# A perceiver layer on one core: first weights' parts and rows ahead of the branch, the plan by a product, an earlier scale, a reordered last block and a regrouped end

**Profiler page.** The page is one execution under the profiler, slowest core; times in us unless marked ns, Lnnn a source line. Parts: engine busy times, 40 slices in busy tenths (PEclk is TensorE's granted clock), DMA queues, the critical chain, the costliest instruction groups (busy, mean ns, idle before and its releaser), DMA issues.

```text
span 1087.8 us, 22528 instructions
## 1 busy us (share of the span) xinstructions
PE 931.0 (86%) x7297; PEld 697.5 (64%) x7297; DVE 669.2 (62%) x1335; ACT 503.0 (46%) x1057; POOL 373.1 (34%) x500
## 2 busy tenths in 40 slices
PE   0898879898788888868879989998978999999995
PEld 0787757686667776657768878887754444444442
DVE  3587667766677766676266556766565447475543
ACT  2565445654455554535233233443445444556551
POOL 1354445444444444430012111221112334454533
PEclk9999999999999999979969999999988989999997
DMA  5532133221232322431355543443321202012011
GB/s 163 167 87 65 58 95 97 87 63 48 81 89 77 88 70 75 112 101 60 79 156 147 137 146 88 139 125 116 97 46 48 68 1 87 31 39 68 20 59 42
DMA packets 100608, 93.02 MB, mean 86 GB/s; under 512 B 45729, under 2 KB 62194, under 8 KB 100466
## 3 DMA queue, kind: packets, MB, share of 16 engines
q1 hardware_dynamic: 99856, 91.11, 28.9%
q10 hardware_dynamic: 578, 0.13, 0.1%
q0 software_dynamic: 32, 0.02, 0.0%
HBM read 74.37 MB, written 12.66 MB: 80 GB/s over the span
## 4 chain that ended last, share of the span: by engine, by line
PE 65%; DVE 14%; issue 10%; ACT 5%; ACTq 1%; DVEq 1%; POOL 1%; DMA 1%; SPq 1%; POOLq 0%
PE bank L245 44%; PE bank L1216 8%; PE bank L220 6%; PE bank L241 4%; DVE f L234 3%; DVE f L508 2%; ACT f L231 1%; DVEq L75 1%; ACTq L75 1%; PE bank L530 1%; ACT f L413 1%; DVE f L471 1%; DVE f L642 1%; DVE f L929 1%; PE bank L216 1%
## 5 line engine op out<-in xcount | busy, mean ns | idle before, releaser
L245 PE MATMUL bank<-f,f 128*128 128x256 f32 (+4 forms) x5032 | 635.4, 302 | 67.9 <-issue 26.3
L245 PEld LDWEIGHTS bank<-f,f 128*128 128x128 f32 (+3 forms) x5032 | 457.5, 162 | 195.7 <-issue 77.2
L220 PE MATMUL bank<-f,f 128*128 128x128 f32 x896 | 133.4, 280 | 60.1 <-DVE f L620 29.3
L234 DVE TENSOR_TENSOR f<-bank,f 128x512 fp32r<-128x512 f32 x211 | 140.7, 684 | 52.6 <-ACT f L231 50.6
L231 ACT ACTIVATE f<-bank 128x512 fp32r<-128x512 f32 x211 | 121.2, 592 | 85.6 <-PE bank L220 80.5
L220 PEld LDWEIGHTS bank<-f,f 128*128 128x128 f32 x896 | 103.6, 143 | 82.8 <-DVE f L620 31.1
L1194 POOL TENSOR_TENSOR f<-f,f 128x512 f32<-128x512 f32 x60 | 76.4, 1274 | 146.6 <-ACT f L1192 146.5
L1216 PE MATMUL bank<-f,f 128*128 128x512 f16 x512 | 124.9, 389 | 0.0
L1197 DVE SCALAR_TENSOR_TENSOR f<-bank,f,f 128x512 f16<-128x512 f32 x64 | 48.0, 750 | 107.0 <-ACT f L1184 73.5
L935 POOL TENSOR_TENSOR f<-f,f 128x512 f32<-128x512 f32 x32 | 33.4, 1045 | 182.8 <-DVE f L932 182.8
L469 POOL TENSOR_TENSOR f<-f,f 128x512 f32<-128x512 f32 x32 | 42.0, 1312 | 155.9 <-ACTq L75 133.2
(11 more groups left out here) (128 smaller groups left out, 989.0 us busy)
## 6 DMA issues: line engine op xcount, KB each, us to landing
f<-in_ctx_dram SPq DMA_DIRECT2D x71, 256.0 KB, 2.8
f<-x_scratch SPq DMA_DIRECT2D x64, 256.0 KB, 3.7
f<-in_x_dram SPq DMA_DIRECT2D x32, 256.0 KB, 3.2
x_scratch<-f SPq DMA_DIRECT2D x32, 256.0 KB, 2.1
f<-in_L_ffn_W_fc_dram SPq DMA_DIRECT2D x32, 256.0 KB, 2.8
f<-in_L_ffn_W_proj_dram SPq DMA_DIRECT2D x32, 256.0 KB, 3.5
f<-in_ktab_dram SPq DMA_DIRECT2D x71, 64.0 KB, 2.0
f<-f SPq DMA_DIRECT2D x64, 64.0 KB, 2.4
```

The lines of the kernel that those rows point to most:

```text
L220: f = lambda e, i=i, a=a: e.transpose(dst[:, i, :], a, ident[0:rows, 0:rows])
L234: return maybe("dve", lambda e: e.tensor_tensor(lo, src, hi.bitcast(F32), ALU.subtract), sem(name + "_lo"), waits, when)
L245: f = lambda e, i=i, a=a, b=b: e.matmul(dst, a, b, start=(first and i == 0), stop=(last and i == n - 1), skip_group_check=check)
```

**Starting point.**

| what | value |
|---|---|
| median of 3 runs | 1093.79 us (1090.33 to 1094.54) |
| the profiled execution | 1089.65 us |
| its span in the trace | 1087.8 us |
| PE busy | 931.0 us (86%) |
| DVE busy | 669.2 us (62%) |
| ACT busy | 503.0 us (46%) |
| POOL busy | 373.1 us (34%) |
| chain that ended last, by engine | PE 65%, DVE 14%, issue 10%, ACT 5% |

**Computes.**

```python
def _layernorm(v): return (v - mean(v)) / sqrt(var(v) + 1e-5)
def reference(x, ctx_1024, mask, rms_scale, q_w, kv_w, out_w, WQ, WK, WV, WO, W_fc, ln_w, ln_b, W_proj):
    # x (32, 64, 512), ctx_1024 (32, 1601, 512), mask (32, 1601), all float32 but the mask
    # cross attention: 4 query heads of 128, one key/value head
    xn, mn = rmsnorm(layernorm(x), rms_scale), rmsnorm(ctx_1024, rms_scale)
    q = rope(xn @ q_w, positions 1601..) * 128 ** -0.5
    k, v = rope(mn @ kv_w[0]), mn @ kv_w[1]
    probs = softmax(where(mask, q @ k.T, -2.38e38))
    x = x + (probs @ v) @ out_w
    # causal self attention: 16 heads of 32
    y = layernorm(x)
    x = x + softmax(causal((y @ WQ) @ (y @ WK).T / sqrt(32))) @ (y @ WV) @ WO
    # feed-forward, weights quantized to -1, 0, 1 by the mean of their magnitudes
    h = gelu(layernorm(x) @ quant(W_fc).T)                      # 512 -> 2048
    x = x + (layernorm(h) * ln_w + ln_b) @ quant(W_proj).T      # 2048 -> 512
    return x
...
```

**Change tried.** The plan's six numbers for each sequence no longer go to memory and back: each is multiplied with a row of the identity, a product with a column of ones puts all on one partition, and DVE copies them out. The mask is loaded by SP; the gather of the kept mask and its transfers are issued by POOL. The first weights' high and low parts, the first rows' normalization, transposition and parts are made ahead of the branch. In the last self attention block (i = 15) the product with the values, the transposition and the output product come later in their slots or in later slots. The scale of the feed-forward weights (`s3_scale`) moves from slot H0 - 1 to B2 + 4, that is from the end of the self attention stage to near its beginning, and its small tiles move to the region of constants. At the end the last square isn't added by POOL but taken into the column sums by four more products; two tiles' work of the next-to-last step goes ahead of the sums; and two of the last four tiles have their correction by ACT and POOL.

```diff
+    P_ = lambda f: QA.op("pool", f, sem("p_pool"))
+    load = lambda dst, src, waits=(): QA.op("sp", lambda e: e.dma_start(dst, src), sem("p_mk"), waits, 16)
+    z = P_(lambda e: e.memset(mk[0:B, 0:128], 0))
+    load(mk[0:B, 128:NT * 128], mask[:, LAST:])
+    load(sq[0:B, :], seq)
+    t = load(mk[0:B, 0:LAST], mask[:, 0:LAST], [z])
+    P_(lambda e: e.memset(mk[0:B, NT * 128:], 0))
     P_(lambda e: e.memset(c0[0:B, 0:8], 0.0))
-    z = P_(lambda e: e.memset(c1[0:B, 0:8], 0.0))
+    P_(lambda e: e.memset(c1[0:B, 0:8], 0.0))
+    P_(lambda e: e.memset(one[0:B, :], 1.0))
     for k in range(FT):
         z = P_(lambda e, k=k: e.memset(tn[0:B, k:k + 1], float(k)))
-    tm = dma(tmask.rearrange("b t k -> b (t k)"), mk[0:B, :], [t, z])
+    D_ = lambda f, waits=(): QB.op("dve", f, sem("p_dve"), waits)
+    tm = QB.op("sp", lambda e: e.dma_start(tmask.rearrange("b t k -> b (t k)"), mk[0:B, :]), sem("p_tm"), [t, z], 16)
...
+    v = D_(lambda e: e.tensor_tensor(dg[0:B, :, :], pl[0:B, :].unsqueeze(1).to_broadcast([B, B, 6]),
+                                     ident[0:B, 0:B].unsqueeze(2).to_broadcast([B, B, 6]), ALU.mult), [v, t_id])
+    w = QB.op("pe", lambda e: e.matmul(bank[0:1, 0:6 * B], one[0:B, 0:1], dg[0:B, :, :].rearrange("p b k -> p (b k)"),
+                                       start=True, stop=True), sem("p_pe"), [v, z])
+    vp = D_(lambda e: e.tensor_tensor(pn[0:B, :], num[0:B, :], sq[0:B, :], ALU.add), [v1, t])
+    w = D_(lambda e: e.tensor_scalar(picked[0:1, :], bank[0:1, 0:6 * B], 1.0, None, ALU.mult), [w])
     fits = picked[0:1, :].rearrange("p (b k) -> p b k", b=B)[:, :, 4]
-    v = D_(lambda e: e.tensor_reduce(onepath[0:1, 0:1], fits, AX.X, ALU.min), [w, tm])
-    g = op("pool", lambda e: e.indirect_dma_start(
+    v = D_(lambda e: e.tensor_reduce(onepath[0:1, 0:1], fits, AX.X, ALU.min), [w])
+    wp = QB.op("pool", lambda e: e.dma_start(places, pn[0:B, :]), sem("p_pl"), [vp], 16)
+    wp = QB.op("pool", lambda e: e.dma_start(pi[:, :], places.rearrange("b (t a) -> (b t) a", a=1).bitcast(U32)),
+               sem("p_pl"), [wp], 16)
+    g = QB.op("pool", lambda e: e.indirect_dma_start(
         km[:, :], None, tmask.rearrange("b t k -> (b t) k"), bass.IndirectOffsetOnAxis(pi[:, 0:1], 0)),
         sem("p_rows"), [wp, tm], 16)
-    rows = dma(kmask.rearrange("b (t k) -> (b t) k", t=FT), km[:, :], [g])
+    rows = QB.op("pool", lambda e: e.dma_start(kmask.rearrange("b (t k) -> (b t) k", t=FT), km[:, :]),
+                 sem("p_km"), [g], 16)
     for eng in ("sp", "act", "pool", "pe", "dve"):
-        op(eng, lambda e: None, None, [v, w])
-    return Q, rows
+        QC.op(eng, lambda e: None, None, [v])
+    return (QA, QB, QC), rows, [sems[k].n if k in ("p_pool", "p_dve", "p_pe") else None for k in sems]
...
+    def op(eng, fn, s=None, waits=(), inc=1):
+
+        return side[0].op(eng, fn, sem("s_e" + eng) if s == "s_e" else s, waits, inc)
...
+    t_rms = dma0("act", rms1[:, :], rms.rearrange("(c p) -> p c", p=128), "s_e_rms", allow_slow_non_contiguous=True)
+    t_xq0 = dma0("act", xq[:, :], xf[0:128, :], "s_e_xq")
     for v in range(2):
-        t_wkv = dma0(wkv_t[:, :, v * 128:(v + 1) * 128],
-                    kvw[v, 0].rearrange("(c p) h -> p c h", p=128), "s_wkv")
-    t_rms = dma0(rms1[:, :], rms.rearrange("(c p) -> p c", p=128), "s_rms", allow_slow_non_contiguous=True)
-    t_xq0 = dma0(xq[:, :], xf[0:128, :], "s_xq")
+        t_wkv = dma0("sp", wkv_t[:, :, v * 128:(v + 1) * 128],
+                     kvw[v, 0].rearrange("(c p) h -> p c h", p=128), "s_e_wkv")
     for n in range(NH):
-        t_wq = dma0(wq_t[:, :, n * 128:(n + 1) * 128],
-                   qw[n].rearrange("(c p) h -> p c h", p=128), "s_wq")
-    dma0(cq[:, :], cosq, "s_rt")
-    t_rt = dma0(sq_t[:, :], sinq, "s_rt")
-    loaded = (len(sems), [t_id, t_wkv, t_rms, t_xq0, t_wq, t_rt])
+        t_wq = dma0("sp", wq_t[:, :, n * 128:(n + 1) * 128],
+                    qw[n].rearrange("(c p) h -> p c h", p=128), "s_e_wq")
+    dma0("sp", cq[:, :], cosq, "s_e_rt")
+    t_rt = dma0("sp", sq_t[:, :], sinq, "s_e_rt")
...
+    def scaled_hi(src, hi, waits):
+
+        return [op("act", lambda e, c=c: e.activation(hi[:, c, :], src[:, c, :], ACT.Copy, scale=rms1[:, c:c + 1]),
+                   sem("hi"), waits) for c in range(4)]
+
+    def scaled_lo(src, hi, lo, waits, ths):
+        for c in range(4):
+            tl = op("dve", lambda e, c=c: e.scalar_tensor_tensor(
+                lo[:, c, :], src[:, c, :], rms1[:, c:c + 1], hi[:, c, :].bitcast(F32),
+                ALU.mult, ALU.subtract), sem("lo"), [ths[c], *waits])
+        return ths[-1], tl
+
+    side[0] = Q0
+    t_r1 = op("pool", lambda e: e.tensor_scalar(rms1[:, :], rms1[:, :], 1.0, 1.0, ALU.mult, ALU.add), sem("r1"), [t_rms])
+    load_xq(0)
+    stage_Q0(0)
+    t_kvh = scaled_hi(wkv_t, Wkvh, [t_wkv, t_r1])
+    t_qh = scaled_hi(wq_t, WQh, [t_wq, t_r1])
+    side[0] = Q1
+    stage_Q1(0)
+    t_Wkv = scaled_lo(wkv_t, Wkvh, Wkvl, [t_wkv, t_r1], t_kvh)
+    stage_Q1b(0)
+    tw1["q"] = scaled_lo(wq_t, WQh, WQl, [t_wq, t_r1], t_qh)
+    side[0] = Q
+    ahead = [(s, s.n) for s in sems.values()]
+    begun = [*begun, *(None if k.startswith("s_e_") else s.n for k, s in sems.items())]
     for c in range(4):
-        at(-11, 7, lambda c=c: stage_WQ(c))
         at(5 + c, 9, lambda c=c: stage_Wo(c))
     at(3, 9, load_wo)
     for b in range(nb):
@@ -704,8 +721,9 @@
             if i:
                 at(s0 - 12, 1.4, lambda i=i: load_xq(i))
                 at(s0 - 7, 1.4, lambda i=i: stage_Q0(i))
-            at(s0 - 6, 8.1, lambda i=i: stage_Q1(i))
-            at(s0 - 5, 8, lambda i=i: stage_Q1b(i))
+            if i:
+                at(s0 - 6, 8.1, lambda i=i: stage_Q1(i))
+                at(s0 - 5, 8, lambda i=i: stage_Q1b(i))
...
-        at(s + 4, 0.5, lambda i=i: s2_PV(i))
+        at(s + 4, 0.5 if i < ni - 1 else 2.6, lambda i=i: s2_PV(i))
         at(s + 4, 0, lambda i=i: res_load(i))
-        at(s + 4, 5.5, lambda i=i: s2_ET(i))
-        at(s + 5 if i else s + 7, 5.6, lambda i=i: s2_O(i))
+        at(s + 4 if i < ni - 1 else s + 5, 5.5 if i < ni - 1 else 1.6, lambda i=i: s2_ET(i))
+        at(s + 5 if 0 < i < ni - 1 else s + 7, 5.6, lambda i=i: s2_O(i))
...
-        free = tok["qk", ni // 2 - 1]
-        tok["free"] = free
...
-        t = D_(lambda e: e.tensor_reduce(mrow[0:2, 0:1], bank[k][0:2, 0:128], AX.X, ALU.max), [tk, *free])
+        t = D_(lambda e: e.tensor_reduce(mrow[0:2, 0:1], bank[k][0:2, 0:128], AX.X, ALU.max), [tk])
...
+    def s3_free():
+        tok["free"] = tok["qk", ni // 2 - 1]
+
+    def s3_turn(i):
+        u = i % 2
+        tok["tb", i] = op("dve", lambda e: e.scalar_tensor_tensor(rs2[:, u, 1:2], mv2[:, u, 0:1], -1.0, rs2[:, u, 0:1],
+                                                        ALU.mult, ALU.mult), sem("f_dv"), [tok["rs", i]])
...
+            if q == last:
+                tok["acc2", g] = [ts, *tok["acc2", g]]
+            else:
+                tp = op("pool", lambda e: e.tensor_tensor(acc[:, v, 1, :], acc[:, v, 1, :], sq3[:, z, :], ALU.add),
+                        sem("f_acc2"), [ts, *tok["acc2", g]])
+                tok["acc2", g] = tok["sqr", z] = [tp]
...
+        if q == last:
+            s3_sum(g, gp, [ts, th])
...
+    def s3_sum(g, gp, waits):
+        a = acc[:, g % 2, 0, :]
+        tok["acc", g] = [op("dve", lambda e: e.tensor_tensor(a, gp, a, ALU.add), sem("f_dv"), [*waits, *tok["acc", g]])]
...
     def s3_plast():
+        for t in (2, 3):
+            s3_p(last - 1, [t])
         for t in range(4):
-            for q in (last - 1, last):
-                s3_p(q, [t])
+            s3_p(last, [t])
...
+                parts = [acc[:, v, z, rows]] + ([sq3[:, last % 2, rows]] if z and g == ng - 1 else [])
+                for n, a in enumerate(parts):
+                    tk = op("pe", lambda e, t=t, z=z, a=a, n=n, m=len(parts) - 1: e.matmul(
+                        bank[k][:, z * 4 + t:z * 4 + t + 1], a, ones[:, 0:1], start=n == 0, stop=n == m,
...
+    def s3_mid(j):
+        g = ng - 1
+        t = op("act", lambda e: e.activation(Po[:, j, :], sums[:, 0, :], ACT.Copy, scale=snm[:, j:j + 1]), sem("f_gelu"),
+               [*tok["nm3", g], *tok["sums"], *d2("fin", g - 1, j)])
+        tok["mid", j] = op("pool", lambda e: e.tensor_tensor(xr3[:, j, :], xr3[:, j, :], Po[:, j, :], ALU.add),
+                           sem("f_acc2"), [t, tok["xb", g * 4 + j]])
+
     def s3_fin(i):
         g, j = i // 4, i % 4
-        tb = op("dve", lambda e: e.scalar_tensor_tensor(xr3[:, j, :], sums[:, 0, :], snm[:, j:j + 1], xr3[:, j, :],
-                                                        ALU.mult, ALU.add), sem("f_dv"),
-                [tok["xb", i], *tok["nm3", g]])
+        if g == ng - 1 and j in (1, 2):
+            tb = tok["mid", j]
...
+        at(s - 1, 1.45, lambda i=i: s3_turn(ni + i))
...
+        if g < ng - 1:
+            at(H0 + 16 * g + 18 + j, 4, lambda i=i: s3_fin(i))
+        else:
```

(111 more changed lines are left out.)

33 lines of the change are left out of this document (7 added, 26 removed).

**Effect.** The edit saved 1.7% of the run time.

The changed kernel takes 1073.6 us (1072.88 to 1074.29, four runs) against 1092.5 us (four runs): a ratio of 0.9833, 95% interval 0.9812 to 0.9854. That is about 18 us less by the ratio and 18.9 us by these two medians. The profiled execution took 1072.88 us, its span 1071.0 us: 16.8 us less than the span before.

What follows compares the result with a forecast made beforehand. The prediction took the kernel as bound by chains, not bandwidth, where the change acts; 13, 4.5, 3 and 2 us summed to 22.5 of 1093.8 us, 1071.3 us, called 1072 us after a little for contention, between 1064 and 1083 us.

Steps and rivals of the forecast that it cites:

- the end: Kernel end: two DVE corrections of 0.75 us go to other engines, POOL's last addition and some products leave the chain: about 2 us.
- The start: Kernel start: plan by product and copy instead of a memory trip, first large product far earlier: 13 us gained.
- the plan's end: At the start: a product and a copy replace the memory trip, putting the decision near 10 us instead of 13.13 us.
- the product's start: At the start: DVE's low parts end near 17 to 18 us, first large product begins at about 18.5 instead of 31.91 us.
- Context loads start only about 3 to 4 us earlier, but they had slack: At the start: context loads gain only about 3 to 4 us, but their slack leaves the 13 us estimate standing.
- what is won ahead of a full stretch stays won: Whole kernel: TensorE is nearly full between the chain-bound places, so time gained ahead of a full stretch should be kept.
- The early scale: Middle: PE's 4.2 us idle before the scale's transposition partly goes, with some of the clock: about 4.5 us gained.
- With the scale long done: Middle: the scale no longer holds PE; only the output's low part at 793.4 us still holds part of that wait.
- The last block: Last attention block: feed-forward work goes into the 4.9 us wait ahead of the values' product: about 3 us.
- the equal wait that the forecast feared: No-gain case: postponed attention work opens an equal wait later; with only 4 us start gain, about 1091 us; within 0.5%: 0.04.

**Why the total came out right, and which of its terms were wrong.**

The forecast was 1072 us with a range of 1064 to 1083 us; measured were 1073.6 us, a ratio of 0.9833 [0.9812, 0.9854]. The forecast gain was 22.5 us in its sum. The profiled spans differ by 16.8 us, and this comes from other places than the sum said. Two terms were much too large, one was too small, the end brought less than half of its term, and one term was missing. That the total still lay in the range was in part luck. Below, the lead is the start of an instruction in the kernel before minus its start in the changed kernel, and places are given by the time in the kernel before; every ratio is to the kernel before on the same chip.

**The main cause of the measured gain** lies around the border of self attention and feed-forward work and inside the latter, not at the start. Of the 16.8 us, 10.8 us arise between 829 and 933 us, of which 5.2 us around the last attention block and 5.6 us at the border of the two feed-forward groups. Behind them stand two edits, the last block's new order and one DVE instruction of a single column that is issued earlier; they were undone one at a time. With the last block's value product, transposition and output product in their old order the kernel took 1076.7 us, a ratio of 0.9877 against 0.9833, and the lead gained in that stretch fell from 5.2 to 0.8 us. With the one-column DVE instruction of the rows' normalization put back behind the two large ones of its step, the kernel took 1079.3 us, a ratio of 0.9893, and the 5.6 us were gone to the last tenth, with 1.5 of the 5.2 us of the stretch before.

**The start, forecast 13 us, kept 4.8 us.** The steps up to the first large product were right: the plan's end was forecast near 10 us and came at 10.2, the product's start at 18.5 us and came at 16.85, even 15 us earlier than before. The step that failed is "Context loads start only about 3 to 4 us earlier, but they had slack", and with it the rule that what is won ahead of a full stretch stays won. The context tiles did have slack, but two small transfers had none. SP issues one context load per 0.9 us and one table load per 0.5 us, all 24 of them before the second block of x rows (31.25 us) and the first kept mask (31.73 us). In the kernel before these came at 34.17 and 34.65 us; DVE did not wait for the first, and POOL waited 4.35 us for the second. Now DVE waits 8.07 us for the first and POOL 13.45 us for the second, and PE stops for 6.32 us and restarts at the lower clock. Of the 15.1 us, 8.2 are lost by 66 us. What causes the stall was shown in two steps: with the x rows alone issued early it stayed (7.38 us, now through POOL and the mask; ratio 0.9849), with both early it shrank to 0.40 us and the lead at 66 us rose from 6.85 to 9.9 us. The ratio was then 0.9807 [0.9779, 0.9836], an interval that overlaps the changed kernel's, so that this makes the whole kernel faster is not shown. The lead didn't rise to 15 us; by the trace the next transfer, 1024 KB of output weights, then held ACT and through it PE for 4.75 us. Another 2.1 us go until 554 us, of which 1.2 us are seen at 12 products that run at the lower clock (2.91 us instead of 1.67) behind waits of the same length as before. Why the clock fell there this time is not settled.

The parts of weights and rows ahead of the branch are still the larger part of what the start brings: with them behind the branch again, the kernel took 1077.7 us, a ratio of 0.9885, the first product started at 28.45 us, and the lead at 66 us was 2.5 us.

**The early scale, forecast 4.5 us, brought nothing that can be measured.** The step that failed is "With the scale long done": the forecast priced the wait that goes and not the one that comes. The scale's transposition stands in PE's program order wherever it is put, and in its new place the DVE reductions before it again stand behind an attention block's work. There PE waits 4.1 and 0.8 us, at 550 us, for the same instructions as before at 795 us, and 3.4 us of the lead go. Of the old wait 2.57 us stay, for the output's low part, as the forecast had said, and 3.7 us of the lead come back. With the scale alone in its old place the ratio was 0.9828 [0.9792, 0.9863], the same as with it in the new one.

**The last block, forecast 3 us, brought 4.4 us of the 5.2 us around it.** The mechanism was right: feed-forward work in front of the value product fills the wait of 4.94 us. With the old order alone put back 3.47 us of it returned, and with the one-column instruction alone put back 1.50 us, so the order did not do it alone. The size was too small since the wait also had a price behind it: the 72 products after it took 4.89 us and take 3.11 us now. Against this stands a new wait of 1.37 us behind the value product, smaller than the equal wait that the forecast feared.

**The missing term.** The diff moves one DVE instruction of a single column by a tenth of an order ahead of two instructions of 0.7 us. The forecast didn't speak of it, and it is worth 5.6 us at the group border and 1.5 us at the last block. ACT's normalization waits for it and PE's transposition for ACT: PE's wait of 2.07 us and the lower clock after it vanish, which is 3.6 of the 5.6 us. The other 2.0 us come from a stretch just before, where PE has no wait in either kernel and the granted clock is 0.69 and then 0.63 over 10 us before, and 0.83 after. They were gone with the instruction put back and there in all six kernels that had it in front; by what path is not known.

**The end, forecast 2 us, brought 0.8 us.** Two corrections of 0.75 us off DVE gave about 1 us. The sums start 0.7 us sooner after the last step, but the eight products more cost 0.9 us of that (24 in 2.84 us against 16 in 1.95 us). This was read from the traces and not tried by itself.

So the sum was near because the terms that failed, 8 us too much at the start, about 4 us at the scale and 1.2 us at the end, were partly made up by the missing 5.6 us and by 2 us more around the last block. Nothing in the forecast pointed at that, so this part is luck.

**What to carry to other kernels.**

When a chain at the start is made shorter, look at the issue order of the queue that feeds the next stage, with the new times: each engine stops at its first transfer that isn't there, and small ones behind a long row of large loads are found only so, one after the other. Moving a short chain of two engines to an earlier slot can move its wait with it, as here: look whether its first part will be ready when the other engine gets there. And look for one-column instructions that stand behind large ones in the program order of a busy engine: putting one back cost 6.5 us by the ratio, and putting all the early parts back behind the branch 5.6 us.

**What the runs showed of the hardware that was not expected.**

A load whose address SP reads from the plan takes 0.91 us of SP's time (four in 3.64 us), one with a register already read 0.47 us (four in 1.88 us), so 24 such loads keep the queue for 19 us, while a tile lands 2.9 us after its issue. A load of x rows, as large as a context tile but with a fixed address, takes 0.43 us, so it is not the size. In two of the variants a group of four table loads took 2.8 and 2.9 us instead of 1.88. The Trainium skill ("DMA: Bandwidth & Descriptors", section "Rules for kernel authors") says that issuing transfers from several engines brings no bandwidth and only saves issue time; the traces agree that the issue time is what is short from 12 to 36 us, where SP issues nearly without a break and the DMA engines are busy for 49 to 78% of each 4 us. No run moved loads to another engine. Later the DMA engines themselves are full: while the output weights land, from 42 to 46 us with both small transfers early, they are busy all the time and move 335 GB/s.

The clock made short waits dear. Behind the wait of 2.07 us the next eight products took 2.89 us instead of 1.89, and behind the gap of 4.9 us in the last block the 72 products took 4.89 us instead of 3.11. On the other hand the granted clock fell in the changed kernel to 0.83 from 90 to 100 us, behind waits of 0.9 and 1.0 us after which it stayed at 1.00 in the kernel before. And it fell at the group border in both kernels, at 890 us of the kernel before, with PE busy throughout, behind 16 products of a single column and four of 6 rows.
